# Sort steps moved into the experts' stage, zero stores moved behind the first loads, a three-bank LayerNorm

**Profile.** One profiled execution on the slowest core, in us unless ns is written; L12 is line 12 of the kernel. 1 busy time (PEld: TensorE's weight loads), 2 busy tenths in 40 slices (PEclk: granted clock), 3 DMA queues, 4 the chain that ended last, 5 costly groups with the idle time before them and its releaser, 6 DMA issues. The chain is left out here.

```text
span 9459.9 us, 109106 instructions
## 1 busy us (share of the span) xinstructions
PE 7937.7 (84%) x35167; PEld 5363.8 (57%) x35167; DVE 6485.2 (69%) x11772; ACT 2189.9 (23%) x4107; POOL 4883.6 (52%) x4497
## 2 busy tenths in 40 slices
PE   6888888859995578888499999999999999999444
PEld 4666666647774234443366766766667667666211
DVE  5666666646666997787367777677777776776587
ACT  3444444423331112222011111111111111111000
POOL 2333333320001426552777777777777777777553
PEclk9888898879997789999699999999999999999777
DMA  2000000011111022232421121121211211111554
GB/s 99 29 28 29 27 26 26 25 71 57 57 57 69 22 49 55 52 49 37 74 47 46 37 46 37 46 46 38 46 42 41 46 38 46 46 37 45 97 188 181
DMA packets 396665, 504.74 MB, mean 53 GB/s; under 512 B 237269, under 2 KB 311822, under 8 KB 373906
## 3 DMA queue, kind: packets, MB, share of 16 engines
q1 hardware_dynamic: 224658, 260.43, 10.1%
q0 software_dynamic: 139392, 67.83, 6.0%
q10 hardware_dynamic: 32256, 171.98, 4.5%
HBM read 239.83 MB, written 263.86 MB: 53 GB/s over the span
## 5 line engine op out<-in xcount | busy, mean ns | idle before, releaser
L1750 POOL DMA_INDIRECT e_row<-rows_dram,e_idx x3328 | 3167.5, 952 | 1023.5 <-issue 1012.6
L1646 PE MATMUL e_found<-e_pieces,e_hot 128*128 128x512 f32 x12288 | 3044.7, 400 | 0.0
L1646 PEld LDWEIGHTS e_found<-e_pieces,e_hot 128*128 128x128 f32 x12288 | 2246.3, 188 | 498.9
L1782 DVE TENSOR_TENSOR e_hot<-e_spread,e_lows 128x1024 fp32r<-128x1024 f32 x770 | 936.1, 1216 | 310.0 <-PE e_spread L1632 310.0
L1807 DVE TENSOR_TENSOR e_prod<-e_found,e_pick 128x512 f32<-128x512 f32 x768 | 530.3, 691 | 800.5 <-PE e_found L1646 795.0
L1812 DVE TENSOR_REDUCE e_row<-e_prod 128x16 f32<-128x512 f32 x768 | 785.3, 1023 | 0.0
L387 POOL COPY a_xc<-a_xp 128x1573 f32<-128x1573 f32 x104 | 411.7, 3962 | 673.0 <-PE a_bank L441 560.4
L1715 ACT ACTIVATE e_ex<-e_dx 128x512 f32<-128x512 f32 x64 | 38.5, 602 | 2932.6 <-DVEq L1843 2932.6
L1659 PE MATMUL e_bank<-e_h,e_w 128*128 128x512 f32 x1024 | 543.3, 657 | 178.1 <-ACT e_hid L1705 178.1
L1053 POOL DMA_INDIRECT c_yt<-yb_dram,keep_slots x256 | 384.3, 1501 | 584.4 <-DVE c_yg L1273 505.1
L396 POOL DMA_INDIRECT xb_dram<-a_so,a_sidx x256 | 251.9, 984 | 735.2 <-DVE a_sidx L669 416.8
(11 more groups left out here) (376 smaller groups left out, 12167.0 us busy)
## 6 DMA issues: line engine op xcount, KB each, us to landing
ys_dram<-e_y ACTq DMA_DIRECT2D x64, 1024.0 KB, 4.0
f_ye<-ys_dram SPq DMA_DIRECT2D x64, 1024.0 KB, 5.0
e_row<-rows_dram,e_idx POOLq DMA_INDIRECT x3328
res_dram<-e_st ACTq DMA_DIRECT2D x64, 768.0 KB
xb_dram<-a_taps SPq DMA_DIRECT2D x4, 5120.0 KB, 31.1
b_tok<-xb_dram SPq DMA_DIRECT2D x80, 256.0 KB, 2.7
yb_dram<-b_y ACTq DMA_DIRECT2D x80, 256.0 KB, 2.0
x_dram<-a_xs SPq DMA_DIRECT2D x9, 2048.0 KB, 6.3
```

The costliest lines, as they stand in the source:

```text
L1646: mm = nc.tensor.matmul(found[k % 2][:].rearrange("p s c -> p (s c)"), hot[:, k % 2, g], pieces[:, q, g].rearrange("p s c -> p (s c)"), st ...
L1750: nc.gpsimd.indirect_dma_start(row[:, s, u], None, rows, bass.IndirectOffsetOnAxis(ap=idx[:, s, u:u + 1], axis=0)).then_inc(gath[s], 16)
L1782: nc.vector.tensor_tensor(hot[:, k % 2], spread[:].unsqueeze(1).broadcast_to([P, HG, P]), lows[:].unsqueeze(2).broadcast_to([P, HG, P]), A ...
```

**Timings so far.**

| what | value |
|---|---|
| measured time, median of 3 | 9455.78 us (9450.75 to 9458.01) |
| the profiled execution's own time | 9461.95 us |
| its span in the trace | 9459.9 us |
| TensorE busy | 7937.7 us (84%) |
| VectorE busy | 6485.2 us (69%) |
| GpSimd busy | 4883.6 us (52%) |
| ScalarE busy | 2189.9 us (23%) |

**Reference program.**

```python
x = x + _L0_conv_ref(_ln_c(x), ...)        # involution: 7x7 taps made per pixel
t = _to_tokens(x)
t = t + _L0_ffn_ref(_ln_t(t), ...)         # 8 experts, one per token, limited capacity
x = _from_tokens(t, x)
x = x + _L1_conv_ref(_ln_c(x), ...)        # 3x3 convolution
t = _to_tokens(x)
t = t + _L1_ffn_ref(_ln_t(t), ...)         # graph attention over 524,288 edges gates 4 experts
x = _from_tokens(t, x)

def _ln_c(v, eps=1e-06):
    m = jnp.mean(v, axis=1, keepdims=True)
    s = jnp.var(v, axis=1, keepdims=True)
    return (v - m) / jnp.sqrt(s + eps)
```

**Modification.**

- Involution: the LayerNorm uses three PSUM banks and three square buffers in place of two, and TensorE's variance product trails the mean product by two tiles in place of one. GpSimd in place of VectorE clears the buffer that the zeros are stored from; ScalarE's queue in place of SyncE's issues the stores, once the first image has landed; ScalarE and VectorE wait for the stores before the first taps are written.
- Experts: tokens, weights and edge columns are loaded in one running sequence over all 80 steps, tokens first. GpSimd's queue loads the sort keys and then clears `v`. VectorE builds the keys in steps 5 to 7 and does one half of a "both" step in each of steps 8 to 79: the 36 steps of k = 1 to 8.
- Third stage: the sort starts at k = 9, its first ten steps ahead of the set-up waits, with `SORT_US` 9.5 in place of 12.5 and what a slot exceeds carried on to the next. The key buffers are now allocated around the stages.

```diff
@@ -92,31 +92,32 @@
             pe.wait_ge(self.squared, base + (t + 1))
-            self.nc.tensor.matmul(self.pv[0:LT, :], self.pick[:, t], self.sq[:, t % 2], start=(t == 0),
+            self.nc.tensor.matmul(self.pv[0:LT, :], self.pick[:, t], self.sq[:, t % 3], start=(t == 0),
                                   stop=(t == LT - 1)).then_inc(self.var_ready, 1)
...
         for t in range(LT):
+            if t >= 3:
+                pe.wait_ge(self.centred, base + (t - 2))
+            self.nc.tensor.matmul(self.pm[t % 3], self.ones[:], x[:, t * NT:(t + 1) * NT], start=True,
+                                  stop=True).then_inc(self.mean_ready, 1)
             if t >= 2:
-                pe.wait_ge(self.centred, base + (t - 1))
-            self.nc.tensor.matmul(self.pm[t % 2], self.ones[:], x[:, t * NT:(t + 1) * NT], start=True,
-                                  stop=True).then_inc(self.mean_ready, 1)
-            if t >= 1:
-                var(t - 1)
+                var(t - 2)
+        var(LT - 2)
         var(LT - 1)
...
         for t in range(LT):
-            if t >= 2:
-                pe.wait_ge(self.normed, base + (t - 1))
-            self.nc.tensor.matmul(self.pm[t % 2], self.spread[:, t], self.rstd[:], start=True,
+            if t >= 3:
+                pe.wait_ge(self.normed, base + (t - 2))
+            self.nc.tensor.matmul(self.pm[t % 3], self.spread[:, t], self.rstd[:], start=True,
                                   stop=True).then_inc(self.factors, 1)
...
             act.wait_ge(self.centred, base + (t + 1))
-            if t >= 2:
-                act.wait_ge(self.var_ready, base + (t - 1))
-            self.nc.scalar.activation(self.sq[:, t % 2], xc[:, t * NT:(t + 1) * NT],
+            if t >= 3:
+                act.wait_ge(self.var_ready, base + (t - 2))
+            self.nc.scalar.activation(self.sq[:, t % 3], xc[:, t * NT:(t + 1) * NT],
                                       ACT.Square).then_inc(self.squared, 1)
...
@@ -260,14 +261,14 @@
-        ln.use([bank[0][:], bank[1][:]], bank[2])
+        ln.use([bank[0][:], bank[1][:], bank[3][:]], bank[2])
...
         bn_chain = sem("a_bn_chain")
-        zeroed = sem("a_zeroed")
+        zeroed, blank = sem("a_zeroed"), sem("a_blank")
...
@@ -342,12 +343,6 @@
-            sp.wait_ge(setup_v, 1)
-            xbz = xb.rearrange("(p r) d -> p (r d)", p=P)
-            step = SLOTS // 4
-            for q in range(4):
-                sp.dma_start(xbz[:, q * step:(q + 1) * step],
-                             taps[:].rearrange("p a b -> p (a b)")[:, 0:step]).then_inc(zeroed, 16)
             with sp.Fori(0, B) as i:
...
@@ -376,6 +371,7 @@
                                     pattern=[[1, P]], channel_multiplier=-1).then_inc(setup, 1)
+            nc.gpsimd.memset(taps[:].rearrange("p a b -> p (a b)"), 0.0).then_inc(blank, 1)
             pool.wait_ge(setup, 7)
...
@@ -506,9 +502,16 @@
             act.wait_ge(ln.made, 6)
+            act.wait_ge(setup_v, 3)
+            nc.scalar.activation(bn[:, 7:8], bn[:, 7:8], ACT.Sqrt).then_inc(bn_chain, 1)
             act.wait_ge(setup_v, 4)
-            nc.scalar.activation(bn[:, 7:8], bn[:, 7:8], ACT.Sqrt).then_inc(bn_chain, 1)
-            act.wait_ge(setup_v, 5)
+            act.wait_ge(loaded, 16)
+            act.wait_ge(blank, 1)
+            xbz = xb.rearrange("(p r) d -> p (r d)", p=P)
+            step = SLOTS // 4
+            for q in range(4):
+                act.dma_start(xbz[:, q * step:(q + 1) * step],
+                              taps[:].rearrange("p a b -> p (a b)")[:, 0:step]).then_inc(zeroed, 16)
             with act.Fori(0, B) as i:
...
@@ -517,6 +520,7 @@
                                          ACT.Relu, bias=bn[:, 6:7], scale=bn[:, 5:6]).then_inc(hid_ready, 1)
+                act.wait_ge(zeroed, 64)
                 for q in range(0, NB3, 2):
...
@@ -582,6 +585,7 @@
                 ln.vector(dve, xs, xc, lambda t: xp[:, 3 + 8 * t:11 + 8 * t, 3:3 + W], 2 * i)
+                dve.wait_ge(zeroed, 64)
                 for q in range(1, NB3, 2):
...
@@ -671,7 +675,19 @@
-def experts(nc, passed, xb, yb, v, edges, ident, w):
+LF = FE.bit_length() - 1
+AHEAD = 8
+
+
+def exchange_half(nc, x, y, k, j, e):
+
+    vx, vy = (z.rearrange("p (n e m two d) -> p n e m two d", e=2, two=2, d=1 << j, m=1 << (k - j - 1))
+              for z in (x[:], y[:]))
+    nc.vector.tensor_tensor(vy[:, :, e, :, e], vx[:, :, e, :, 0], vx[:, :, e, :, 1], ALU.min)
+    return nc.vector.tensor_tensor(vy[:, :, e, :, 1 - e], vx[:, :, e, :, 0], vx[:, :, e, :, 1], ALU.max)
+
+
+def experts(nc, passed, xb, yb, v, edges, keys, ident, w):
...
@@ -723,30 +743,42 @@
         def _(sp):
-            sp.wait_ge(zeroed, 1)
-            vz = v.rearrange("(q p f) c -> q p (f c)", q=4, p=P)
-            for q in range(4):
-                sp.dma_start(vz[q], zeros[:]).then_inc(cleared, 16)
-            with sp.Fori(0, E0 // 2) as i:
-                hist.load(sp, i)
-                for s in range(2):
-                    e = 2 * i + s
-                    for dst, src in ((w1[:, s], w["w1"][e]),
-                                     (w2[:, s], w["w2"][e].rearrange("(f p) d -> p f d", p=P)),
-                                     (b1[:, s], w["b1"][e]), (b2[:, s], w["b2"][e].broadcast_to([P, P]))):
-                        sp.dma_start(dst, src).then_inc(wload[s], 16)
-                for t in range(TURN):
-                    if t >= 4:
-                        sp.wait_ge(turned, TURN * i + (t - 3))
-                    sp.dma_start(tok[:, t % 4], xn[TURN * i + t]).then_inc(xload[t % 4], 16)
-                sp.wait_ge(y_ready, TURN * i + TURN)
-                sp.sem_inc(passed, 1)
+            def weights(e):
+                for out, from_ in ((w1[:, e % 2], w["w1"][e]),
+                                   (w2[:, e % 2], w["w2"][e].rearrange("(f p) d -> p f d", p=P)),
+                                   (b1[:, e % 2], w["b1"][e]), (b2[:, e % 2], w["b2"][e].broadcast_to([P, P]))):
+                    sp.dma_start(out, from_).then_inc(wload[e % 2], 16)
+
+            for n in range(E0 * STEPS):
+                i, t = divmod(n, TURN)
+                if n >= 4:
+                    sp.wait_ge(turned, n - 3)
+                sp.dma_start(tok[:, n % 4], xn[n]).then_inc(xload[n % 4], 16)
+                if n == 3:
+                    weights(0)
+                    hist.load(sp, 0)
+                    weights(1)
+                if t == STEPS and i + 1 < turns:
+                    sp.wait_ge(hist.split, 3 * (i + 1))
+                    hist.load(sp, i + 1)
+                if n >= STEPS and n % STEPS == 6 and n // STEPS + 1 < E0:
+                    sp.wait_ge(y_ready, n // STEPS * STEPS)
+                    weights(n // STEPS + 1)
             sp.wait_ge(cleared, 64)
...
             nc.gpsimd.memset(zeros[:], 0.0).then_inc(zeroed, 1)
+            pool.wait_ge(xload[3], 16)
+            pool.wait_ge(wload[1], 64)
+            for key, from_ in zip(keys, (dst, src)):
+                pool.dma_start(key[:].bitcast(I32), from_).then_inc(keys_loaded, 16)
+            pool.wait_ge(zeroed, 1)
+            vz = v.rearrange("(q p f) c -> q p (f c)", q=4, p=P)
+            for q in range(4):
+                pool.dma_start(vz[q], zeros[:]).then_inc(cleared, 16)
+            pool.wait_ge(keys_loaded, 32)
...
@@ -824,10 +856,30 @@
             hist.first(dve)
-            with dve.Fori(0, E0 // 2) as i:
+            key, low = (z[:].bitcast(I32) for z in keys)
+
+            def key_sort(n):
+                if n == MAKE - 3:
+                    dve.wait_ge(keys_loaded, 32)
+                    nc.vector.tensor_scalar(key, key, 256.0, None, ALU.add).then_inc(key_step, 1)
+                elif n == MAKE - 2:
+                    dve.wait_ge(key_step, 1)
+                    nc.vector.tensor_scalar(key, key, 15, None, ALU.logical_shift_left).then_inc(key_step, 1)
+                elif n == MAKE - 1:
+                    dve.wait_ge(key_step, 2)
+                    nc.vector.tensor_tensor(key, key, low, ALU.bitwise_or).then_inc(key_step, 1)
+                elif n >= MAKE:
+                    k, j, e = halves[n - MAKE]
+                    a = (n - MAKE) // 2 % 2
+                    if e == 0:
+                        dve.wait_ge(key_step, 3 + n - MAKE)
+                    exchange_half(nc, keys[a], keys[1 - a], k, j, e).then_inc(key_step, 1)
+
+            for i in range(turns):
                 hist.begin(dve, i)
...
                     hist.make(dve, i, t)
+                    key_sort(TURN * i + t)
                     if t % STEPS == 0:
...
@@ -851,17 +904,17 @@
 N = M
-LF = FE.bit_length() - 1
 RES = HF + 2 * NH
 BIG = 1e30
-SORT_US = 12.5
-
-
-def combine_conv_sort(nc, x1, yb, x3, hn, rows, adst, v, first_i, keep, ln, ident, w, edges):
+SORT_US = 9.5
+EARLY = 10
+
+
+def combine_conv_sort(nc, x1, yb, x3, hn, rows, adst, v, first_i, keep, ln, ident, w, edges, buf):
...
     slots_all, gates_all = keep
```

(90 more changed lines are left out.)

**Outcome.** Change in run time: -2.6%.

The changed kernel takes 9211.17 us (median of 8 runs, 9191.36 to 9221.42) against 9451.48 us measured beside it: ratio 0.9743, 95% interval 0.9733 to 0.9754, so 2.6% faster, 240 us. The prediction said 9215 us.

What follows compares the result with a forecast made beforehand. The prediction took VectorE to bound the third stage's ramp and TensorE the later part, with each stage's savings adding up. Terms of -45 - 30 - 25 - 140 gave -240 us: 9215 us, range 9130 to 9310.

Steps and rivals of the forecast that it cites:

- the ramp of the third stage: Third stage before the first convolution: VectorE, busy 197 of 200 us, is the bound; it shrinks by about 80 us.
- the tail: Third stage behind the last convolution: the prediction names no change there, counted as 0.
- the convolutions: Third stage's later part, TensorE busy 264 of 300 us: at most its 12% idle time to give, about -60 us.
- the experts' stage: Experts: -35 us from earlier tokens, up to 10 us lost to key building and a busier queue; -25 us in the sum.
- The half steps fit into VectorE's idle time in the experts: Experts: a half sort step of 2.5 us fits VectorE's 3.3 us idle per step; key building and queue may cost 10 us.
- The third stage gains about 140 us: Third stage: about 80 us from the VectorE-bound ramp and about 60 from the TensorE-bound part, -140 us.
- Less sort work is what helps: Third stage: 36 sort steps of 4.9 us, 177 us, and the key building leave it, behind the -140 us.
- Nothing moves behind the last convolution: Third stage's tail: no term in the prediction, counted as 0.
- The zero stores ahead of the first image cost 45 us: Involution: the first image lands before about 25 us, not 76; the wait before the taps costs little, about -45 us.
- The third bank saves 0.25 us for each of 128 tiles, 30 us: Involution's LayerNorm: part of TensorE's 0.86 us wait for VectorE's subtraction goes, 0.25 us a tile, -30 us.
- Tokens first and no wait at the turns give 35 us: Experts: 32.9 us of token waits at three turns mostly go and the stage starts about 10 us earlier, -35 us.
- The strongest way to the other side: Experts' steps overfill, 177 us reappear there, TensorE-bound third-stage slots gain nothing: some 9480 us; chance of slower 0.02.

**Why the prediction was right, and what in it was wrong.**

The main cause is the shorter queue of VectorE in the slots of the third stage, where its sort steps had stretched the slots: 36 sort steps went into idle time of the experts' stage, and the others could be laid thinner. With both undone, the sort put back as it was and all else as changed, the kernel took 9334.8 us in place of 9211.17: 124 us of the gain of 240. The third stage grew by 134.7 us and the experts' stage shrank by 8.5. That this run undid the sort's parts together leaves open what the move alone, the ten steps ahead of the set-up waits and the carrying on from slot to slot are worth each.

The forecast of -240 us met the measured -240.3, and that is in part luck. Of its terms in the traces the ramp of the third stage gave 43 us less than forecast and the tail cost 25 that were not reckoned with, while the convolutions gave 77 more and the experts' stage 14 more.

Point by point:

- *The half steps fit into VectorE's idle time in the experts, at the risk of 10 us.* Right: VectorE idled 3.3 us a step and a half step takes 2.4; the pitch stayed at 9.89 us, and mainly the last step of a turn, which has less of TensorE's work to hide behind, grew, from 6.5 to 8.8 us. With the sort put back the stage was 8.5 us shorter, although building the keys then cost its last step 4.3 us; the half steps alone cost about 13.
- *The third stage gains about 140 us, 80 in its ramp, where VectorE was taken for the bound, and 60 where TensorE was.* The sum was right (149.5), the split was the step that failed. The ramp gave 37 us: VectorE's work in it fell only from 186 to 178 us, because later sort steps took the place of those that left (130 us of work on the keys for 138). What was saved is mostly idle time at its front, 57 us before and 28 after, now filled by the ten steps laid ahead of the set-up waits; with the sort put back it was 57 us again. Between the first and the last convolution the stage gave 137. There TensorE was busy 1093 of 1279 us, and the prediction took that for a bound and priced what it could give at 60 us. But TensorE lost 100 of its 186 idle us, and its busy time fell by another 38. The granted clock rose from 0.92 to 0.96, yet the convolutions' own products took 519 and 518 us, so how much of the 38 the clock gave is not shown. A busy share of 85% was not a floor.
- *Less sort work is what helps.* Only part of it. With the same sort steps laid into slots of 12.5 us in place of 9.5 the third stage took 54 us more, with VectorE's busy time equal to a hundredth of a us. That fits slots that last as long as the longer of TensorE's products and VectorE's queue in them, and the waits bear it out. VectorE was there ahead of the convolution's result, and waited for it, in 22 of 64 slots before and in 44 after; with the thicker slots in 20 of the first 50, and in all of the last 14, where the sort runs out. Its mean busy share (895 of 1212 us, 74%, between the convolutions with the thicker slots) does not show this. So some 54 of the 135 us of the stage come from laying the steps thinner. The move made room for that: at 9.5 us a slot all the steps of the sort together would, by the program's own rule, have run on 32 slots behind the last convolution. Thin slots without the move were not run.
- *Nothing moves behind the last convolution.* Wrong by 25 us, a term put at nothing without a reason. At 9.5 us a slot the sort reaches slot 71, the convolutions end at slot 63, and the tail grew from 126 to 151 us, with VectorE busy 76 us of it for 38. But the tail does not end with the sort: VectorE's last operation on the keys ends 33 us ahead of the last scatter's end. It lasts as long as that scatter, 64 indirect transfers that GpSimd issues: these took 96.5 us before, 121.6 after, and 81.9 with the thicker slots, where no sort step runs beside them and the tail took 111 us (the last section has the rows).
- *The zero stores ahead of the first image cost 45 us.* Right: TensorE starts 48.1 us earlier, and 7.1 go back at the wait for the stores ahead of the first taps. The stores end at 79.2 us, where the prediction had 78; the other work is done by 69.4 where it had 75, so ScalarE waits 9.9 us. With the stores put back ahead of the loads the involution stage ended 36.1 us later and the kernel took 9239.82 us, 29 more.
- *The third bank saves 0.25 us for each of 128 tiles, 30 us.* The size was near (24 us in the stage; with two banks again it ended 23.8 us later, the kernel took 9228.99 us, 18 more), the reason wrong. The wait of 0.86 us was one of the weight load while TensorE's product ran; the tiles come every 2.01 us with two banks and with three. What the ring saves is 1.6 us for each of sixteen LayerNorms, at the front, where VectorE's eight subtractions take 12.9 us for 14.8.
- *Tokens first and no wait at the turns give 35 us.* It is some 48: with the half steps taken out, the experts' stage was 819.9 us for 867.6 before. The start was mis-sized: the first result comes 22.7 us into the stage for 46.3, 24 us earlier where 10 were predicted. At the three turns the longest step fell from 27.1 us on average to 17.8 without the half steps. The loads were not put back by themselves, so how much of the latter is the loads and how much the loops written out on VectorE and SyncE stays open.
- *The strongest way to the other side.* Overfilled steps in the experts' stage and no gain in the third were to give some 9480 us. The prediction's own terms give about 9530 for it (9456 - 45 - 30 - 25 + 177). It did not happen.

The parts account for nearly the whole: 124 (sort) + 29 (stores) + 18 (ring), each the difference of a run with that part undone, and 48 + 15 us that the run with the sort put back still had over the kernel before, in the experts' and the third stage (1632.6 for 1647.4 us, 9 of the 15 in VectorE's work of the ramp, its keys being built earlier), make about 234 of 240 us. That these run times add up is an assumption; no run undid two of the parts, and single runs of the changed kernel differ by up to 30 us.

**What to carry to other kernels.**

Work that an off-path engine does in fixed slots beside a busy engine is not free because that engine is idle a fifth of the stage: ask in how many slots it arrives last, and spread the work thinner where it does. What then runs behind the last slot of the other engine has a price of its own, here 40 us, which is to be set against the gain. Idle time that recurs in every step of a stage (here 3.3 us, eighty times) can take work of the next stage in pieces cut to fit, if its inputs are there early. And before a wait of a weight load is priced, see whether the matrix engine itself is idle in it.

**What the runs showed of the hardware that was not expected.**

Moving the clearing of the buffer to GpSimd held up VectorE. The timeline of the kernel after:

```profile
10.88 14.17 POOL L374 MEMSET a_taps<- 128x16900 f32 x1
...
15.05 0.53 DVE L568 COPY a_canvas<-a_w2t 33x49 f32<-33x49 f32 x4
15.51 0.34 DVE L570 TENSOR_REDUCE a_wsum<-a_w2t 33x4 f32<-33x196 f32 x1
15.88 9.26 DVE L572 COPY a_wsumt<-a_wsum 33x128 f32<-33x128 f32 x1
16.02 9.12 DVE L575 TENSOR_SCALAR a_bn<-a_bn 32x1 f32<-32x1 f32 x1
```

Two operations that took 0.22 and 0.13 us in the kernel before end at 25.1 us, as GpSimd's memset does (10.88 + 14.17 = 25.05), while the reduction and four small copies before them ran as long as in the kernel before (0.34 and 0.53 us). The two lie on the path to TensorE's start at 27.87 us, which so comes some 9 us later. Little of that was lost in the end. The first taps, at 79.29 us, wait for the last zero store, whose source that memset clears:

```profile
79.29 1.29 ACT L527 ACTIVATE a_taps<-a_bank 121x507 f32<-121x507 f32 x2 [9.86 <-DMA xb_dram<-a_taps]
```

The stores were issued from 27.45 us on and could not have been before 25.05, so an estimate from these rows is 2.4 us lost; no run had the clearing elsewhere and the stores behind the loads. The Trainium skill, "SBUF — State Buffer", section "Who interferes with whom", states that GpSimd and VectorE share a port pair, that copies and tensor-scalar operations can run in a two-port mode and then contend for it while reductions on this chip don't, and that the one that comes second waits for the whole instruction. The trace agrees for the reduction and for the two operations that were held; whether the four copies ran outside that mode it does not show.

Sort steps slow the issue of GpSimd's indirect transfers too, and this is what lengthened the tail. The tail of the kernel after:

```profile
4211.65 0.98 POOL L1114 DMA_INDIRECT v_dram<-c_tab,keep_first_i  x1 [0.30 <-issue]
...
4213.26 2.29 DVE L1377 TENSOR_TENSOR keys<-keys 128x2048 f32<-128x2048 f32 x1 [11.86 <-ACT keys L1273]
...
4214.22 2.18 POOL L1114 DMA_INDIRECT v_dram<-c_tab,keep_first_i  x1 [0.30 <-issue]
...
4215.46 2.28 DVE L1378 TENSOR_TENSOR keys<-keys 128x2048 f32<-128x2048 f32 x1
...
4216.71 1.90 POOL L1114 DMA_INDIRECT v_dram<-c_tab,keep_first_i  x1 [0.30 <-issue]
...
4327.10 0.98 POOL L1114 DMA_INDIRECT v_dram<-c_tab,keep_first_i  x1 [0.30 <-issue]
```

Issuing one takes 0.98 us beside an idle VectorE and 1.90 to 2.18 us, about a sort operation's length, beside its two-input operations on 2048 elements; some, beside other operations between, take up to 5.2 us. Of the 64 issues of the last scatter 27 took over 1.5 us, and together they took 39.7 us longer than 64 times 0.98. With the thicker slots the sort ends ahead of this scatter, and all 64 issues take 0.98 us; the first and the last of them:

```profile
4300.69 0.98 POOL L1114 DMA_INDIRECT v_dram<-c_tab,keep_first_i  x1 [55.24 <-ACT c_tab L1302]
...
4381.59 0.98 POOL L1114 DMA_INDIRECT v_dram<-c_tab,keep_first_i  x1 [0.31 <-issue]
```

That scatter lasts 81.9 us for 121.6, 39.7 us less, and the tail 111 us for 151. So the sort steps behind the last convolution cost their 40 us through the scatter beside them. In the kernel before 6 of the 64 issues were slow, and the scatter took 96.5 us.
